# Statistics reordered in the prologue, five low halves moved on GpSimd, and copies and a store moved in the tail of a two-layer convolution kernel

## The diff under test

Five edits. (1) In the prologue VectorE takes one band of the maxima of chunk 2 between the two halves of chunk 3's statistics, and one band of chunk 1 ahead of the second half's scaling; the other two bands of chunk 2 go ahead of the shifted bias. TensorE's second group mean goes behind the first unit of chunk 1 instead of the fourth of chunk 0, and the second group variance behind the third unit of chunk 1 instead of its first. (2) In the first step ScalarE splits the two passes of `first_moments(2)` around `y_high(0, 0)`, and VectorE takes `y_low(0, 0)` ahead of a half of chunk 1's moments. (3) In each step GpSimd makes the low halves of tile 4 (units 16 to 19) ahead of the `hl` low halves of chunk 2 instead of behind them. (4) In the tail the four DMAs of the second half of chunk 3's T copy are issued by ScalarE, ahead of `root_second`, instead of by SyncE between the V copies of chunks 0 and 1. (5) The store of image 2's chunk 2 goes behind the V copies of image 3's chunk 3.

```diff
--- before.py
+++ after.py
@@ -66,8 +66,8 @@
 DYN_ORDER = (1, 2, 0)
 TAP_ORDER = (4, 3, 5, 6, 7, 8, 0, 1, 2)
 WARM_MATMULS = (8, 4, 8)
-FIRST_MEAN_AFTER = 3
-FIRST_VARIANCE_AFTER = 0
+FIRST_MEAN_AFTER = 0
+FIRST_VARIANCE_AFTER = 2
 FIRST_INPUTS_AFTER = 0
 FIRST_DYN_AFTER = 2
 
@@ -399,14 +399,13 @@
                     copy_t(n, c, 1)
                 copy_v(n, 0, 0)
                 copy_v(n, 0, 1)
-                copy_t(n, 3, 1)
                 copy_v(n, 1, 0)
                 copy_v(n, 1, 1)
                 copy_v(n, 2, 0)
                 copy_v(n, 2, 1)
-                store(n - 1, 2)
                 copy_v(n, 3, 0)
                 copy_v(n, 3, 1)
+                store(n - 1, 2)
                 store(n - 1, 3)
                 for c in range(Q - 1):
                     store(n, c)
@@ -489,9 +488,9 @@
                 x_low(n, range(12, 16))
                 low_half(n - 1, 1, 0)
                 low_half(n - 1, 1, 1)
+                x_low(n, range(16, 20))
                 low_half(n - 1, 2, 0)
                 low_half(n - 1, 2, 1)
-                x_low(n, range(16, 20))
                 low_half(n - 1, 3, 0)
                 low_half(n - 1, 3, 1)
                 if n + 1 < N:
@@ -663,8 +662,9 @@
                     elif t <= 2:
                         dyn_high(0, t - 1)
                 dyn_high(0, 2)
-                first_moments(2)
+                first_moments(2, (0,))
                 y_high(0, 0)
+                first_moments(2, (1,))
                 x_high(1, range(XS_RING))
                 kernels(0)
                 y_high(0, 1)
@@ -753,6 +753,12 @@
                 n = N - 1
                 for c in range(Q):
                     square(n, c, 2)
+                act.wait_ge(x1_done, N * CUNITS)
+                act.wait_ge(hl_lo, 2 * n * Q)
+                for q in range(4):
+                    lo = q * PLANE + HALF_PLANE
+                    act.dma_start(t_at(n, 3)[64 + q:P:4, :].rearrange("p (j m) -> p j m", j=GQ),
+                                  x_at(n, 3)[:, lo:lo + HALF_PLANE]).then_inc(t_in[3], 16)
                 root_second(n)
                 for c in range(Q):
                     converted(n, c, 0)
@@ -1088,8 +1094,8 @@
                         dyn_low(0, t - 1)
                 dyn_low(0, 2)
                 kernel_maximum()
+                y_low(0, 0)
                 moments(1, 1, FIRST_HALF)
-                y_low(0, 0)
                 kernel_scales()
                 moments(1, 1, SECOND_HALF)
                 residual(0, 0)
@@ -1237,13 +1243,14 @@
             maxima(0, 1, (1,))
             first_scaled(0)
             moments(0, Q - 1, range(BANDS))
+            maxima(0, 2, (0,))
             moments(0, Q - 1, range(BANDS, 2 * BANDS))
             first_means(1)
             first_variances(1)
+            maxima(0, 1, (2,))
             first_scaled(1)
-            maxima(0, 1, (2,))
+            maxima(0, 2, (1, 2))
             shifted_bias()
-            maxima(0, 2)
             maxima(0, 3)
             centred(0)
             first_step()
@@ -1302,10 +1309,10 @@
                 pe.wait_ge(first_stat, 3)
                 for t in range(NT):
                     first_unit(0, t)
+                for t in range(NT):
+                    first_unit(1, t)
                     if t == FIRST_MEAN_AFTER:
                         first_group_mean(1)
-                for t in range(NT):
-                    first_unit(1, t)
                     if t == FIRST_VARIANCE_AFTER:
                         first_group_variance(1)
                 pe.wait_ge(first_stat, 6)
```

## The program it belongs to

```python
def conv_block_0(x):                       # x: 32 x 512 x 48 x 48, 512 = 32 groups of 16 channels
    g = gn(x)                              # group norm over 16 channels x 48 x 48
    f = relu(Wc @ g + bc)                  # 512 -> 128 channels
    gk1 = relu(mean(g, pixels) @ Wc.T + bc)
    g_kern = gk1[:, :, None] * Wkk + bkk   # 9 taps per channel
    xm = g.reshape(N, C, 3, H//3, 3, W//3).max(axis=(3, 5))   # 9 maxima per channel
    sk = relu(Wc @ xm + bc)
    dynW = relu(Wck @ stack([g_kern, sk]) + bck)   # each image's own 3x3 kernels, 128 x 128 x 9
    y = conv3x3(f, dynW) + b_ad
    return Wf @ y + bf                     # 128 -> 512
x = x + conv_block_0(x)
x = x + grouped_conv3x3(gn(x), kernels)    # every image its own kernels, 32 groups of 16 channels
```

## Baseline

| | |
|---|---|
| time, median of 2 runs | 415.5 us (415.11 to 415.9) |
| profiled execution: its own time, and span of its slowest core (core 3) | 416.28 us, 414.6 us |
| spans of cores 0 to 7 | 413.4, 408.7, 409.6, 414.6, 406.9, 412.7, 409.5, 414.3 us |
| mean granted TensorE clock, share of full speed | 0.975 to 0.988 |
| busy, core 3: PE, DVE, ACT, POOL | 367.1, 261.1, 224.2, 148.4 us |
| chain that ended last, by engine | PE 31%, DVE 10%, ACT 9%, SyncE's queue 8%, DMA 7%, issue 6%, POOL 5% |
| POOL's idle time before the low halves of `hl` (L465) | 106.2 us, of which 105.7 us until ACT's `hl` (L535) |
| the DMA that reads the kernels of layer 2 (`big<-kw`) | 31.5 us from issue to landing |

### One profiled run, no edit

How to read it: one execution, slowest core, us unless ns; L and a number is a source line. 1 busy time by engine, 2 the same in 40 slices (tenths; PEclk the granted TensorE clock), 3 DMA queues, 4 the chain that set the end, 5 groups by cost and what they waited for, 6 DMA issues and landing times.

```text
span 414.6 us, 10246 instructions; the slowest of 8 cores (406.9 to 414.6 us)
## 1 busy us (share of the span) xinstructions
PE 367.1 (89%) x4223; PEld 299.3 (72%) x4223; DVE 261.1 (63%) x591; ACT 224.2 (54%) x344; POOL 148.4 (36%) x102
## 2 busy tenths in 40 slices
PE   0978899977999799799999899899999999867875
PEld 0744688866788688678788688778788888656764
DVE  6756899765149387878148478878244344686632
ACT  4434878576926506466936506466937525587200
POOL 1023339016852503626762603626664422300000
PEclk9999999998999899999999899999999999996998
DMA  8999000114499672795698672694592948869996
GB/s 232 305 335 311 25 1 2 57 46 127 125 224 241 179 260 55 253 286 140 214 251 239 180 276 74 224 287 134 205 217 76 287 118 261 220 191 216 289 362 279
DMA packets 35024, 80.87 MB, mean 195 GB/s; under 512 B 4929, under 2 KB 21314, under 8 KB 31394
## 3 DMA queue, kind: packets, MB, share of 16 engines
q1 hardware_dynamic: 34978, 80.22, 66.8%
HBM read 21.94 MB, written 18.87 MB: 98 GB/s over the span
## 4 chain that ended last, share of the span: by engine, by line
PE 31%; DVE 10%; ACT 9%; SPq 8%; DMA 7%; issue 6%; POOL 5%; ACTq 0%; DVEq 0%
PE pcd L1377 13%; SPq L342 5%; PE pab L1259 5%; ACT big L522 4%; DMA vv<-hl 4%; PE pab L1260 4%; PE pab L1261 4%; SPq L319 3%; POOL hl L465 3%; ACT hl L535 3%; DVE big L1047 2%; POOL xs L482 2%; DVE mx L856 2%; DVE big L1059 2%; PE pcd L1259 1%
## 5 line engine op out<-in xcount | busy, mean ns | idle before, releaser
L465 POOL TENSOR_TENSOR hl<-big,hl 128x1152 f16<-128x1152 f32 x24 | 55.4, 2314 | 106.2 <-ACT hl L535 105.7
L1377 PE MATMUL pcd<-vv,k_h 64*64 64x288 f16 x1792 | 89.8, 292 | 4.0 <-issue 2.8
L482 POOL TENSOR_TENSOR xs<-big,xs 128x480 fp32r<-128x480 f32 (+1 forms) x60 | 70.1, 1195 | 51.5 <-ACT xs L553 51.5
L1059 DVE SCALAR_TENSOR_TENSOR big<-pcd,kout,big 128x576 f32<-128x576 f32 x64 | 51.9, 812 | 39.2 <-PE pcd L1377 39.0
L1259 PE MATMUL pab<-fh,dynh 128*128 128x480 f32 (+1 forms) x180 | 71.4, 397 | 2.0 <-DVE fl L1030 1.7
L1377 PE MATMUL pcd<-vv,k_l 64*64 64x288 f16 x896 | 70.5, 291 | 1.4 <-issue 1.4
L1261 PE MATMUL pab<-fh,dynl 128*128 128x480 f32 (+1 forms) x180 | 69.6, 387 | 0.0
L1260 PE MATMUL pab<-fl,dynh 128*128 128x480 f32 (+1 forms) x180 | 69.4, 386 | 0.0
L522 ACT ACTIVATE big<-big,b_t,s_t 128x1152 f32<-128x1152 f32 x32 | 42.8, 1339 | 40.6 <-DMA big<-big 32.1
L1377 PEld LDWEIGHTS pcd<-vv,k_h 64*64 64x64 f16 x1792 | 53.7, 107 | 14.8 <-issue 10.1
L1047 DVE SCALAR_TENSOR_TENSOR big<-pcd,cols,big 128x480 f32<-128x480 f32 (+1 forms) x80 | 51.4, 695 | 13.2 <-PE pcd L1261 13.2
(11 more groups left out here) (158 smaller groups left out, 525.1 us busy)
## 6 DMA issues: line engine op xcount, KB each, us to landing
big<-big SPq DMA_DIRECT2D x128, 144.0 KB, 3.4
out<-big SPq DMA_DIRECT2D x15, 1152.0 KB, 5.7
vv<-hl SPq DMA_DIRECT2D x104, 156.5 KB, 4.2
big<-x SPq DMA_DIRECT2D x12, 1152.0 KB, 10.1
big<-x SPq DMA_DIRECT2D x8, 576.0 KB, 9.9
big<-kw SPq DMA_DIRECT2D x1, 2048.0 KB, 31.5
fh_half<-fl_half SPq DMA_DIRECT2D x8, 156.5 KB, 3.0
xs_half<-hl SPq DMA_DIRECT2D x8, 156.5 KB, 4.4
```

The lines of the kernel that those rows point to most:

```text
L465: pool.tensor_tensor(hl_data(n, c, g, 1), x_planes(n, c, g).rearrange("p (q a w) -> p q a w", q=2, w=HW), hl_data(n, c, g, 0), ALU.subtrac ...
L482: pool.tensor_tensor(xs_natural(1, n, i), by_plane(x_tile(n, c, t)), f32(xs_natural(0, n, i)), ALU.subtract).then_inc(xs_lo, 1)
L1059: vec.scalar_tensor_tensor(out=dst, in0=acc, scalar=kout[:, 2:3], in1=dst, op0=ALU.mult, op1=ALU.add).then_inc(out_done, 1)
L1377: ins = pe.matmul(acc, w_[64 * h:64 * h + 64, p, tap, :], v[64 * h:64 * h + 64, j, low, rows, kc:kc + HW], start=tap == 0 and term == 0, s ...
```

## Forecast, written ahead of the run

The limits taken were TensorE's waits for VectorE (prologue), GpSimd (steps) and V copies (tail), with DMA engines full for the last 35 us. 1.3 + 1.5 + 1.5 = 4.3 us off gave 411.2 us, 408.0 to 414.3 us 8 times in 10.

## Timing with the edit

About level: a run takes 0.36% less time than it did.

The change made the kernel a little faster, by about a third of what was forecast. Over 43 runs the changed kernel has a median of 415.81 us (412.12 to 433.14); the kernel before, in 42 runs beside it, has 416.91 us. The ratio is 0.9964, with a 95% interval of 0.9948 to 0.998: 1.5 us of 417, between 0.8 and 2.2. (The 415.5 us given before were two runs.) The slowest core of the profiled execution is core 6 here and was core 3 before, so its rows are compared by what each waits for, not by their clock time.

What follows compares the result with a forecast made beforehand.

Steps and rivals of the forecast that it cites:

- 1.3 us from the prologue: Prologue: kernel inputs 2.0 us earlier as TensorE multiplies through its waits; 1.3 us survives VectorE's wait for layer-2 kernels.
- 1.5 us from GpSimd's order in the steps: Steps: TensorE's 3.9 us of waits for GpSimd's low halves go; part returns behind tile 4, leaving 1.5 us.
- 1.5 us from the tail: Tail: T copies stop holding up chunk 1's V copies and leave the full DMA stretch; 1.5 us.
- The forecast way to the slower side: Tail: costly ScalarE issues delay image 3's scales by 2 us, later store lengthens TensorE's 2.83 us stall; 417.5 us.

Runs made afterwards that it cites:

- the kernel with SyncE's issues: Changed kernel with the four T copies of chunk 3 issued by SyncE again, store still last; ratio to the kernel before 0.9892, then 0.9996.

## Looking back

### Why the prediction was wrong

The prediction forecast 4.3 us, as three terms: 1.3 us from the prologue, 1.5 us from GpSimd's order in the steps, 1.5 us from the tail. 1.5 us were measured (ratio 0.9964, 0.9948 to 0.998), and the time of 415.8 us lay outside the range of 408.0 to 414.3 us. The main cause is that two of the three terms were waits of TensorE that really went away but came back elsewhere: GpSimd's ahead of the next operand that TensorE needs, the tail's ahead of the V copies that come just before. (A V copy is a DMA that puts normalised data where layer 2's products read it, a T copy one that puts the image where layer 2's output is added.) The tail edits gave nothing that the runs can see: without them the kernel had a ratio of 0.9953 (0.9912 to 0.9993), with them 0.9964. GpSimd's order gave about 0.5 us, in image 3 alone. What is left of the gain, about 1 us, fits the 0.9 us by which the prologue edits brought image 1's statistics forward in the changed kernel's profiled execution.

**The prologue: the step held.** It was forecast that the kernel inputs of image 0 come 2.0 us earlier and that 1.3 us of that outlast VectorE's wait for the layer-2 kernels. Averaged over the cores the kernel inputs came 16.4 us after TensorE's first product before and 14.5 us after it in every kernel with the prologue edits: 1.9 us. Image 1's group mean (the first small product of its statistics) came 0.9 us earlier in two profiled executions with these edits, that of the changed kernel among them, and 1.9 to 2.3 us earlier in five others. The difference lies in the wait that the forecast named. Averaged over the cores VectorE waited 1.5 us for the DMA of the layer-2 kernels in the two executions with 0.9 us, and 0.5 to 0.9 us in the five others.

**The steps: the wait was removed, and returned under other names.** The forecast took 1.5 us of TensorE's 3.9 us of waits for GpSimd's halves of x, and expected the rest to return as waits for ScalarE and VectorE. This is the first step that failed: the term was mis-sized, 1.5 us where about 0.5 us came. The 3.9 us were core 3's, the longest of the eight; averaged over the cores it was 1.9 us (1.06, 0.63 and 0.19 us in images 1, 2 and 3). All of it went away, and in images 1 and 2 all of it returned. In image 1, averaged over the cores, TensorE's waits, worked out from the idle times in the timelines, changed so (columns: the kernel before, with the prologue edits alone, with these and GpSimd's order, and two executions of the changed kernel):

```
us                            before  prologue  prologue +     changed  changed,
                                      alone     GpSimd's order          again
GpSimd's halves of x          1.06    0.83      0              0        0
group mean, for VectorE       2.00    1.72      2.62           2.63     2.89
product, for VectorE's big    0.30    0.35      1.49           2.22     0.93
first conv, for VectorE's fl  3.32    3.32      3.82           3.83     3.82
all waits                     7.46    7.02      8.72           9.47     8.44
```

TensorE waits longer for VectorE: for the statistics of the next image's chunk 3, which VectorE can only take once that chunk has landed, and for VectorE's additions to `big`. The traces show how tightly the landing holds the next step: in the ten profiled executions image 2's group mean came 2.50 us after the landing of that image's chunk 3 on 72 of 80 cores, and 2.7 to 3.9 us after it on the other 8. The landing itself came no earlier with GpSimd's order: counted from the layer-2 group mean of image 0, 75.6 to 76.3 us without it and 75.9 to 77.7 us with it. The sum of the waits rose by more than the 0.83 us that was taken away, so TensorE's earlier arrival does not explain all of it; what else came later is open. Images 1 and 2 together (from the layer-2 group mean of image 0 to that of image 2; it is the small product with which an image's statistics for layer 2 begin) took 185.1 to 185.8 us in three executions without the edit and 183.7 to 187.4 us in seven with it (mean 185.5 and 185.9 us), no gain within a spread of 3.7 us between executions. Image 3 has no next image to load, and there the gain shows on every core of the changed kernel: 77.73 us before, 77.17 us after. That the landing of chunk 3 paces images 1 and 2 is read from the traces; no run moved the landing by itself.

**The tail: the wait that the sum counted went away, and one of the same size, left out of the sum, came in its place.** It was forecast that V copies of chunk 1 come earlier, that ScalarE has room for the issues, and that the copies leave the full stretch of the DMA engines. TensorE's wait of 1.28 us for chunk 1's V copies did go, and ScalarE's root, from which the scales are made, was not delayed. The second step that failed is the one that counted 1.5 us for what the four copies leave and nothing for what they enter; what it measured is 1.9 us gained and 2.1 to 2.5 us lost. They now run beside SyncE's own T copies and just ahead of the first V copies. The DMA issues from image 3's layer-2 group mean to its first product of layer 2 (count, KB each, median us to landing), before, core 3:

```profile
big<-big SPq DMA_DIRECT2D x14, 144.0 KB, 3.5
fh_half<-fl_half SPq DMA_DIRECT2D x8, 156.5 KB, 3.0
```

and in the changed kernel, core 3:

```profile
big<-big SPq DMA_DIRECT2D x10, 144.0 KB, 5.8
fh_half<-fl_half SPq DMA_DIRECT2D x8, 156.5 KB, 3.8
...
big<-big ACTq DMA_DIRECT2D x3, 144.0 KB, 5.7
```

A T copy takes 5.8 instead of 3.5 us, a V copy 3.8 instead of 3.0 us. The busy share of the DMA engines in the 10 us after the group mean rose, over the cores, from 0.69 and 0.60 to 1.05 and 1.10. So the normalising waits for a T copy of chunk 0 and begins 5.4 instead of 4.4 us after the group mean in the changed kernel, and the first product of image 3's layer 2 came 18.4 to 18.8 us after the group mean instead of 16.3 us, in all four executions in which ScalarE issues the copies, and 16.3 to 16.6 us in the six others. From there to chunk 1 it took 8.0 to 8.1 us instead of 9.9 us. Minus 1.9 and plus 2.1 to 2.5 us: TensorE began chunk 1 26.5 to 26.8 us after the group mean, where it was 26.2 us before and 26.0 to 26.5 us in all executions with SyncE's issues. The Trainium skill says it in its page Trainium Kernel Development and Optimization, under Key Constraints: DMAs issued from SyncE, ScalarE and GpSimd run on the same 16 engines and interleave, and several issuers save only issue time. The trace agrees that the copies share the engines, with 5.8 against 3.5 us per copy. The Trainium skill's page Perfetto Trace Analysis, under DMA Optimizations, advises balancing over issuing engines where descriptor generation is the limit; here 2.5 us of SyncE's issues went away and nothing was gained, and the busy share of the DMA engines, averaged over the cores, was 1.05 and 1.10 at the new place and 1.08 at the old one (15 to 20 us after the group mean).

**There is no sign that left-over DMA work sets the end.** From chunk 1's first product on, the time to the last VectorE output is 26.5 to 27.2 us in all ten profiled executions, whatever was done to copies and stores. With the store put back in its old place the gap that the changed kernel has in its DMA work 25 to 35 us after the group mean was mostly filled (busy share 0.80 to 0.92 and 0.82 to 0.98), and the end moved by 0.3 to 0.4 us only. In this stretch TensorE's products of 12 pairs take their time, and besides TensorE stands still without a releaser in the profile for 4.7 to 5.5 us after chunk 1's first product, averaged over the cores, in each of the ten executions.

**The forecast way to the slower side** had the issues on ScalarE delay the scales by 2 us. The issues took 2.63 us against 2.48 us on SyncE and did not delay the root; what the copies delayed was other DMAs. Nor did the later store lengthen the stall near the end by itself: with the store put back TensorE still stood still for 5.2 us after chunk 1's first product, against 5.4 and 5.5 us.

### What to carry to other kernels

Before a wait is counted as gain, name what the waiting engine needs next and how long before that it becomes ready: a wait of 1.9 us ahead of one operand was worth 0.5 us here, as the next operand was no earlier. When a DMA is moved, price the stretch that it enters as well as the one that it leaves; a second issuing engine moves the issue, not the transfer. And read such a wait from all cores: 3.9 us on the slowest core was 1.9 us on average.

### What the runs showed of the hardware

TensorE stops inside a pair of layer 2, between two products that wait for no semaphore. The stop at 403.66 us in the kernel before (2.83 us) and that at 403.92 us in the changed kernel (3.30 us) both leave five of a group of eight products to do. Counted from image 3's layer-2 group mean on, all 167 such stops of over 0.9 us in the ten profiled executions stand in front of one of five products, though not each of the five has one in every execution, and 155 of them in front of one of four that lie 126 or 127 recorded products apart. The commonest place, on 76 of 80 cores, has stops of 1.1 to 4.2 us; the DMA engines are full there (share 0.93 to 1.04, 329 to 428 GB/s). The page of the changed kernel has packets on a queue of their own (packets, MB, share of 16 engines):

```profile
q8 instruction: 33, 0.54, 0.6%
```

These packets have 16384 bytes each, and all 167 stops end 1.2 to 1.7 us after the end of such a packet. So the traces speak for loads of instructions that come late; that the stores in front of them make them late was not tried. A stop costs more than its length: after the stop at 403.66 us the granted clock was at its lower level of 1.2 GHz from 404.7 to 408.1 us, and eight products took 0.86 us there where they had taken 0.51 to 0.54 us.

The same kernel differs between executions more than this change is worth. Of a pair of neighbouring cores one often takes 2 to 5 us more over image 1 (95.9 and 93.2 us on cores 0 and 1 of the kernel before, 96.8 us on core 7 beside 91.7 us on core 6), and not the same one in each execution, and the kernel with SyncE's issues had a ratio of 0.9892 in one session and 0.9996 in the next. For a change of 0.4% the stage times, averaged over the cores, told more of what each edit did than the ratios.
